# Graph convolution on one core: later strips' lower runs and re-reads are fetched during the sweep

### What does this kernel compute?

```
# x [8192, 128], adj [8192, 8192] (nonnegative, sparse, stored dense), W [128, 128], all float32
h = maximum(layernorm(x), 0)                     # no scale or shift, eps 1e-5
A = adj + eye
d = sum(A, axis=1) ** -0.5
out = x + relu((d[:, None] * A * d[None, :]) @ (h @ W.T))
```

### Which lines change?

The planner's constants EARLY, BACKLOG and POOL change, and its estimates of durations. With EARLY on, as long as less than 32 units (a quarter of a block each) wait for TensorE, the next run to be fetched is a lower run of this strip or any later one, or a re-read, if the degrees of all its columns are known; otherwise it is a far or band run of the strip that is being swept. A session of a strip in a PSUM bank no longer ends because only re-reads are left. Fetches stand in the timeline as soon as their raw buffer is planned to be free. The pool holds 13 blocks and not 14. To make room for sums of all 16 strips, the scratch that ScalarE's sums write to is laid over two other tiles (in float32), and the weights' staging tile over one of them. The input rows of the next strip are asked for one strip ahead.

```diff
-POOL = 14
+POOL = 13
 NACC = 6
-EARLY = False
-BACKLOG = 20
+EARLY = True
+BACKLOG = 32
 HELP = 3
-US_PER_MB = {1: 4.2, 2: 3.5, 3: 3.2, 4: 3.0}
-US_LAND = 2.0
+US_PER_MB = {1: 4.9, 2: 3.9, 3: 3.5, 4: 3.3}
+US_LAND = 2.5
-US_FETCH_LAG = 1.0
+US_MIX_LAG = 4.0
...
-                    if g < G and g > started:
-                        started = g
-                        put(t, "x", g)
-                        dve_jobs.append((t + 12, 2.2, "normalise", g))
+                    if len(hidden_at) < min(g + 1, G) and not (hidden_at and (not hidden_at[-1] or hidden_at[-1] > t)):
+                        put(t, "x", len(hidden_at))
+                        dve_jobs.append((t + 12, 2.2, "normalise", len(hidden_at)))
+                        hidden_at.append(None)
                         dma += 1.2
...
-                    fetched_at = max(fetched_at, raw_free_at[n % RAW] + US_FETCH_LAG, dma - 5.0)
+                    fetched_at = max(fetched_at, raw_free_at[n % RAW])
...
-                        pe_jobs.append((dve + 0.2, US_MIX, "mix", arg))
+                        pe_jobs.append((dve + US_MIX_LAG, US_MIX, "mix", arg))
...
-                        put(dve + 0.2, "scale", arg)
-                        ready[arg] = dve + US_SCALE + 0.2
+                        scale_at = max(dve, hidden_at[arg] or t + 5.0) + 0.2
+                        put(scale_at, "scale", arg)
+                        ready[arg] = scale_at + US_SCALE
...
+                        put(max([t - 4.0] + [at + 0.01 for at in stored_at[-2:-1]]), "again_x", arg)
                         put(act, "add", arg)
-                        put(act + 4.0, "store", arg)
+                        stored_at.append(max([act + 4.0] + stored_at[-1:]))
+                        put(stored_at[-1], "store", arg)
...
-        far_sums = sb("far_sums", [P, KEEP, NQ * max(plan.far_runs), SUB])
+        far_sums = sb("far_sums", [P, 2, NQ * max(plan.far_runs), SUB])
...
-        w_rows = sb("w_rows", [P, D])
+        w_rows = fin[:, 0, :]
...
-        junk = sb("junk", [P, 2, RUN * P], BF16)
+        junk = (total, fin[:].rearrange("p t d -> p (t d)"))
...
-                    if run.strip >= KEEP:
-                        act.wait_ge(degree_ready, run.strip - KEEP + 1)
+                    if run.strip >= (KEEP if run.kept else 2):
+                        act.wait_ge(degree_ready, run.strip - (KEEP if run.kept else 2) + 1)
...
-                    nc.scalar.activation(junk[:, sums % 2, 0:run.width * P], rows_of(n)[:, u], ACT.Copy,
+                    nc.scalar.activation(junk[sums % 2][:, 0:run.width * P], rows_of(n)[:, u], ACT.Copy,
                                          accum_out=to).then_inc(act_summed, 1)
```

More of the change, by code:

```diff
@@ L5 @@
 F32 = mybir.dt.float32
-BF16 = mybir.dt.bfloat16
 ALU = mybir.AluOpType
@@ L87, in __init__ @@
         run, part, g = None, 0, 0
-        started = -1
         finish_at = fetched_at = 0.0
+        stored_at, hidden_at = [], []
         def put(at, *what):
@@ L106, in end_session @@
             s = holder.pop(i)
-            s["end"] = len(self.blocks) - 1
             if not rows_left[i]:
@@ L235, in __init__ @@
                         bank_free.append((act, s["bank"], s))
+                    elif what == "hidden":
+                        hidden_at[arg] = act
                     elif what == "finish":
+                        put(max([t - 4.0] + [at + 0.01 for at in stored_at[-2:-1]]), "again_x", arg)
                         put(act, "add", arg)
-                        put(act + 4.0, "store", arg)
+                        stored_at.append(max([act + 4.0] + stored_at[-1:]))
+                        put(stored_at[-1], "store", arg)
                 elif to_sum:
@@ L261, in __init__ @@
                     else:
-                        put(pe - 5.0, "again_x", arg)
                         act_jobs.append((pe + 0.2, 1.9, "finish", arg))
@@ L276, in __init__ @@
                     s = holder[i]
+                    s["end"] = len(self.blocks)
                     put(t, "block", len(self.blocks))
@@ L465, in _ @@
         def _(sp):
-            sp.dma_start(w_rows[:], w[:, :]).then_inc(w_in, 16)
+            sp.dma_start(w_rows, w[:, :]).then_inc(w_in, 16)
             fins = stores = 0
@@ L567, in _ @@
                     else:
-                        to = far_sums[:, run.strip % KEEP, NQ * run.number + part, u:u + 1]
-                    nc.scalar.activation(junk[:, sums % 2, 0:run.width * P], rows_of(n)[:, u], ACT.Copy,
+                        to = far_sums[:, run.strip % 2, NQ * run.number + part, u:u + 1]
+                    nc.scalar.activation(junk[sums % 2][:, 0:run.width * P], rows_of(n)[:, u], ACT.Copy,
                                          accum_out=to).then_inc(act_summed, 1)
@@ L624, in _ @@
                     else:
-                        to = far_sums[:, run.strip % KEEP, NQ * run.number + part, :]
+                        to = far_sums[:, run.strip % 2, NQ * run.number + part, :]
                     nc.vector.tensor_reduce(to, rows_of(n), AXX, ALU.add).then_inc(dve_summed, 1)
@@ L651, in _ @@
                     if plan.far_runs[g]:
-                        nc.vector.tensor_reduce(far_sum[:], far_sums[:, g % KEEP, 0:NQ * plan.far_runs[g], :].rearrange(
+                        nc.vector.tensor_reduce(far_sum[:], far_sums[:, g % 2, 0:NQ * plan.far_runs[g], :].rearrange(
                             "p k u -> p u k"), AXX, ALU.add)
@@ L692, in _ @@
             pe.wait_ge(ident_ready, 1)
-            nc.tensor.transpose(aux[:, 0:P], w_rows[:], ident[:]).then_inc(wT_made, 1)
+            nc.tensor.transpose(aux[:, 0:P], w_rows, ident[:]).then_inc(wT_made, 1)
             fins = 0
```

### Where does the old version spend its time?

The page is one execution under the profiler, slowest core; times in us unless marked ns, Lnnn a source line. Parts: engine busy times, 40 slices in busy tenths (PEclk is TensorE's granted clock), DMA queues, the critical chain, the costliest instruction groups (busy, mean ns, idle before and its releaser), DMA issues. The chain is left out here.

```text
span 1377.1 us, 12645 instructions
## 1 busy us (share of the span) xinstructions
PE 979.8 (71%) x2305; PEld 432.6 (31%) x2305; DVE 655.4 (48%) x982; ACT 735.5 (53%) x2470; POOL 129.4 (9%) x343
## 2 busy tenths in 40 slices
PE   0014054755858788698787867977859999989987
PEld 0001021322323333243333323423324444444443
DVE  0303314363343654666555535545646566675630
ACT  6877887877878887787685445556520000000001
POOL 0101101011010110110110101001001000000001
PEclk9956576878779899899998988988979999999999
DMA  9999999999999999998999698999989999999951
GB/s 276 335 316 272 297 278 295 336 316 261 307 283 289 335 338 290 255 309 228 287 312 229 157 224 193 228 221 208 222 219 256 259 301 290 285 307 285 279 134 54
DMA packets 251359, 363.79 MB, mean 264 GB/s; under 512 B 27920, under 2 KB 107920, under 8 KB 251280
## 3 DMA queue, kind: packets, MB, share of 16 engines
q1 hardware_dynamic: 134928, 185.72, 50.8%
q10 hardware_dynamic: 116352, 177.26, 47.2%
HBM read 358.68 MB, written 4.19 MB: 263 GB/s over the span
## 5 line engine op out<-in xcount | busy, mean ns | idle before, releaser
L711 PE MATMUL acc<-pool,S 128*128 128x512 f32 x2048 | 959.2, 631 | 252.7 <-DVE pool L615 213.1
L615 DVE STREAM_TRANSPOSE pool<-raw 128x512 f32<-128x512 f32 (+3 forms) x760 | 615.5, 866 | 532.0 <-POOL raw L512 219.3
L569 ACT ACTIVATE junk<-raw 128x512 bf16<-128x512 f32 (+3 forms) x1164 | 657.9, 566 | 283.7 <-DMA raw<-adj 172.9
L711 PEld LDWEIGHTS acc<-pool,S 128*128 128x128 f32 x2048 | 412.0, 204 | 777.8 <-issue 737.1
L569 ACT ACTIVATION_READ_ACCUMULATOR junk<-raw 128x1 f32 x1164 | 217.1, 186 | 0.0
L589 ACT ACTIVATE fin<-aux,factor 128x128 f32<-128x128 f32 x64 | 18.3, 368 | 340.7 <-PE aux L732 233.6
L512 POOL TENSOR_TENSOR raw<-raw,ident 128x32 f32<-128x32 f32 x256 | 56.2, 251 | 620.6 <-DMA raw<-adj 620.6
L722 PE MATMUL fold<-near_sum,same_row 128*32 128x4 f32 x128 | 4.1, 189 | 115.6 <-DVE near_sum L654 115.6
L722 PEld LDWEIGHTS fold<-near_sum,same_row 128*32 128x32 f32 x128 | 2.7, 117 | 128.1 <-DVE near_sum L654 125.1
L528 POOL TENSOR_TENSOR factor<-degree,minus_half 128x4 f32<-128x4 f32 x16 | 16.3, 1018 | 229.9 <-DVE degree L660 162.3
L732 PE MATMUL aux<-wT,total 128*128 128x128 f32 x128 | 20.7, 313 | 20.1 <-DVE total L681 14.2
(11 more groups left out here) (20 smaller groups left out, 25.4 us busy)
## 6 DMA issues: line engine op xcount, KB each, us to landing
raw<-adj SPq DMA_DIRECT2D x560, 256.0 KB, 8.8
raw<-adj ACTq DMA_DIRECT2D x560, 256.0 KB, 9.5
raw<-adj SPq DMA_DIRECT2D x72, 192.0 KB, 7.8
raw<-adj ACTq DMA_DIRECT2D x72, 192.0 KB, 9.1
raw<-adj SPq DMA_DIRECT2D x72, 128.0 KB, 6.0
raw<-adj ACTq DMA_DIRECT2D x72, 128.0 KB, 6.8
raw<-adj SPq DMA_DIRECT2D x72, 64.0 KB, 4.1
raw<-adj ACTq DMA_DIRECT2D x72, 64.0 KB, 4.6
```

Source lines behind the costliest of these rows:

```text
L569: nc.scalar.activation(junk[:, sums % 2, 0:run.width * P], rows_of(n)[:, u], ACT.Copy, accum_out=to).then_inc(act_summed, 1)
L615: last = nc.vector.transpose(to, of)
L711: last = nc.tensor.matmul(acc[s["bank"]][:], S[:, j, t, :], pool_t[:, SUB * home + t].rearrange("p m r -> p (m r)"), start=k == s["begin"] ...
```

### How fast was the old version?

| | before |
|---|---|
| median of 3 runs | 1378.51 us |
| profiled execution, its time / its span | 1378.94 / 1377.1 us |
| TensorE (PE) busy | 979.8 us (71%) |
| ScalarE (ACT) busy | 735.5 us (53%) |
| VectorE (DVE) busy | 655.4 us (48%) |
| GpSimd (POOL) busy | 129.4 us (9%) |
| HBM read / written | 358.68 / 4.19 MB |
| mean granted TensorE clock | 0.874 |

### What did the forecast say?

It took the transfers to be the limit: 1378.5 us less 75 (slow middle) and 25 (drain) gives about 1278, put at 1272 with some uneven rate between 1000 and 1100 us gone; range 1215 to 1365 us.

### Did it help?

New time over old: 1.0314, so slower.

The changed kernel takes 1417.92 us, the median of 4 runs (1412.69 to 1426.88), against 1376.26 us for the kernel before in the same session: 1.0314 times, 95% interval 1.0252 to 1.0376. It is 41 us slower, where 106 us faster was forecast. The profiled execution has a span of 1410.8 us.

A forecast was written before the change was run, and what follows sets the result against it.

The forecast's parts named there:

- the transfers are the limit: Over the whole span, 363.79 MB move at a mean of 264 GB/s, and this bounds the time.
- the change moves the same bytes: Over the whole span, the change leaves the 363.79 MB as they are; whole bytes at 293 GB/s would take 1242 us.
- the slow middle: From 700 to 1000 us, 65.9 MB moved in 300 us; at 293 GB/s that is 225 us, saving 75 us.
- the end: The last 77 us, a drain of 9.2 MB at 119 GB/s; some 25 us of a 46 us difference are saved.
- the costs: Smaller pool, a few more merges and float32 scratch: a few us off the path.
- pool homes full of unmultiplied blocks: From 700 to 1000 us, blocks TensorE must still multiply hold transfers; SyncE's issues wait 237.0 us for transposes.
- spreading the lower runs: Lower runs and re-reads go over the whole sweep, taking the slow middle and part of the drain off the path.
- TensorE gets work once the first four strips are known: In the sweep, early lower runs feed TensorE from then on; far runs are fetched whenever 32 units wait.
- strongest way to a slower time: Pool of 13 filled by waiting band blocks and early runs: 400 us more near 255 GB/s, about 1430 us; slower 0.16.

### Why was the prediction wrong?

The prediction said: the transfers are the limit, the change moves the same bytes, so what counts is their rate. That held: 363.8 MB both times, the mean rate 264 GB/s before and 258 after, 1376 and 1418 us. What failed is what it took the rate to hang on. It expected 75 us from the slow middle and 25 us from the end, and put the costs at a few us. The middle moved more, 133.0 MB from 600 to 1100 us instead of 117.5, but the 600 us ahead of it moved 162.9 MB instead of 179.0, so at 1100 us both kernels were level; and the end became 34 us longer. The largest cost that a run isolates is the earlier place of the fetches among ScalarE's sums, 17 of the 41 us.

**The step that failed: it read the slow middle as a matter of the pool alone.** Between 700 and 1000 us the kernel before gets 215 to 227 GB/s, and SyncE's issues wait 237 of 300 us for transposes. The prediction concluded that pool homes full of unmultiplied blocks held the transfers, and that spreading the lower runs would bring 293 GB/s and 75 us. Waits for homes were real: VectorE's transposes waited 75.6 us there for TensorE to empty them. But the change did not remove them. They were 83.1 us in the same stretch afterwards, and rose from 126.7 to 207.0 us over the span. And there was a second cause. ScalarE issues half of each load, in order with its sums; in that stretch its half came 3.7 to 8.7 us behind SyncE's, because it stood behind sums that waited for data (89.4 us in those 300 us). With all loads issued by SyncE, one queue carried 207 to 236 GB/s in every 100 us up to 1600 us, near the rate of the slow middle. With only ScalarE's fetches of the last four strips moved ahead, and the pool and the order of loads unchanged, the kernel before took 1349.6 us instead of 1375.1, while the waits for homes stayed (80.6 us). So about 25 us were to be had from the place of an issue, with the order of the loads left alone. A late issue is not the whole of it either: in the changed kernel from 900 to 1000 us ScalarE's half is only 0.3 us late, VectorE waits 43.4 us for homes, and the rate is 205 GB/s at a DMA share of 0.77.

**The cost that it left out: fetches placed earlier.** The diff drops the lag of 1.0 us behind a buffer's release, and with it the bound that kept a fetch to at most 5 us ahead of its planned transfer. So in the changed kernel ScalarE's fetches often stand directly behind the sum they wait for. ScalarE then drains that sum and issues for 0.85 us before the next one, 3.55 us for a load instead of 2.94. Its waits for its own sums rose from 32.5 to 134.2 us, and the first 300 us moved 82.0 instead of 90.3 MB, 28 us at 295 GB/s. The first 84 loads are the same in both kernels, and the next one was issued 27 us later, at 280 us; with the former placement back it was issued at 255 us. Over the whole kernel, putting the former placement back alone gave 1400.8 us instead of 1417.9; putting the new one into the kernel before gave 1395.1 us instead of 1379.5. That is 16 to 17 us in either kernel, net of what an early fetch gains in the lower runs. Lag and bound were put back and taken out together; in the planner of the kernel before, the bound placed 48 of the first 84 fetches and the lag 36, so the loss is not that of the microsecond alone.

**The order itself gives little.** The prediction said that TensorE gets work once the first four strips are known. It got that work in one burst, 100 of the 100 us from 300 us on, but the burst stood ahead of the sweep: the next strip was scaled at 490 us instead of 296, and from 500 to 600 us TensorE was busy for 48.5 us. From 300 to 600 us it was busy for 216 us, against 224 before. Moving 33.6 MB of re-reads ahead of the sweep's end took that end from 1017 to 1168 us and left 53 blocks behind it instead of 90, 243 us instead of 360. The part behind the sweep is 117 us shorter and the sweep 151 us longer: the transfers were moved and not removed, and the 25 us that the prediction took off the end were not saved. At 1100 us both kernels had done nearly the same matmuls (1493 and 1500 of 2048 records). In the 200 us behind it the kernel before, with all its sums done, had TensorE busy for 191.0 us at 290 GB/s; the changed one still had to scale its last three strips, and had TensorE busy for 175.7 us at 258 GB/s. At 1300 us it had 181 records left instead of 132. That these late sums hold TensorE is read from the traces, and no run isolates it. With re-reads and later strips' lower runs not taken early (EARLY off) the changed kernel took 1428.2 us, so the new choice of runs is worth 5 to 10 us there, and within the noise of the two comparisons perhaps nothing.

**What stays open.** With the former placement back, 21 us above the kernel before are left, and no run isolates them. The kernel with the new placement, EARLY off and everything else as changed is 33 us above the kernel before with the same placement. A pool of 14 took back 7 to 11 us, near what the runs can tell apart. The new estimates cost nothing there (1427.4 us with the former ones), and the float32 scratch is no suspect, as a sum takes 0.61 us either way and the two kernels with equal estimates are within 2 us of each other at strip 6. Most of these 33 us arises between strips 7 and 12, where BACKLOG 32, the smaller pool and the new US_MIX_LAG reorder lower and far runs; these were not separated. The prediction's strongest way to a slower time was homes filled by band blocks and early runs, with 400 us more near 255 GB/s. It came true in part: from 300 to 600 us VectorE waited 45.4 us for homes instead of 0.8, and from 400 to 600 us the rate was 255 and 245 GB/s. But these waits are as long with EARLY off (212.7 us over the span) and with 14 homes as well (210.6 us), so neither the early runs nor the smaller pool alone explains them, and the slow opening has another cause.

### What carries over to other kernels?

When an engine that computes also issues transfers in order, the place of an issue has two wrong sides. Directly behind the work it waits for, the engine idles (up to 1.0 us for a load here); behind work that waits for data, that half of the load starts late (up to 8.7 us in the mean of a stretch). Before a slow stretch is put down to a full buffer, compare the issue times of the two queues for the same load, and ask of a late transpose whether it waits for room or for data. And when the same bytes are only reordered, price the stretch that they are moved into as well as the one that they leave.

### What did the runs show of the hardware?

One issuing queue carried 219 GB/s of these loads (rows of up to 2 KB, four transfers of 256 KB each for a full load), with its packets under way for 102.3% of the 16 engines' span; the two queues together reached 309 to 315 GB/s over 100 us. With SyncE alone its 1552 issues of loads took 1129 us of the 1664 us span: 823 of them took under 0.5 us, and 648 took 0.7 us or more, where with two queues 15 of SyncE's 776 did.

The Trainium skill, DMA: Bandwidth & Descriptors, section Issuing engines are not separate DMA queues, says that transfers from several engines run on the same 16 DMA engines and that issuing from more than one saves only the sequencer's time, which it calls usually small. For these transfers a second issuer was worth more than that: 1667.5 us with one against 1376.6 us with two. Whether SyncE's time in issues was the limit with one queue, or its issues were long because the queue was, no run here separates.

The estimates of a planner act through the order of instructions alone, and that can be much. With EARLY on, pool 13 and the former placement, the former estimates took the kernel from 1400.8 to 1449.6 us. From 300 to 400 us, where the loads are the same, ScalarE's half went from 3.1 to 9.8 us late and the rate from 282 to 229 GB/s.
